# A sequence kernel's first stage: the encoding made four tiles at a time between the first groups of the embedding, its inputs loaded in slices, its loop written out

## The diff under test

The angles and sines are worked out for four tiles at a time: the first quarter ahead of group 1, and quarter n inside group n, for n of 1, 2 and 3. On VectorE a quarter's angles stand ahead of `encode(n + 1)`; on ScalarE its sines stand ahead of the taking out of Q of group n. The small scalar operations now stand ahead of the first angles. VectorE starts when three inputs are there instead of ten, x comes in three loads, and the biases have a wait of their own. The loop over pairs of groups is written out on all engines. GpSimd's work is the same.

```diff
--- before.py
+++ after.py
@@ -93,15 +93,17 @@
 
         spare = mem.attn[:, :, :, :].rearrange("p s t d -> p (s t d)")
         room = [spare[:, SEQ * i:SEQ * i + SEQ] for i in range(4)]
-        angle, turns, reduced = (room[i].rearrange("p (t f) -> p t f", f=P) for i in range(3))
+
+        QUARTERS = TPB // GT
+        angle, turns, reduced = (room[2][:, GT * P * i:GT * P * i + GT * P].rearrange("p (t f) -> p t f", f=P) for i in range(3))
         scal = sb("scal", [P, 8])
-
-
         x0T, qkf = (room[i].rearrange("p (j k t) -> p j k t", j=2, k=KD) for i in range(2))
         x0 = room[3].rearrange("p (j t d) -> p j t d", j=2, d=D)
         parts = sb("parts", [P, 2, 2, PARTS, KD, 512], F32R)
         pT, pQ, pK, pV = (ps(n, [P, KD, 512]) for n in ("pT", "pQ", "pK", "pV"))
-        x_in, c_in = sem("a_x_in"), sem("a_c_in")
+        angle_in, w_in, c_in = sem("a_angle_in"), sem("a_w_in"), sem("a_c_in")
+        x_in = [sem(f"a_x_in{i}") for i in range(3)]
+        X_LOADS = (0, GT), (GT, TPB), (TPB, TILES)
         dve_s = sem("a_dve")
         square_ready, root_ready = sem("a_square"), sem("a_root")
         angles_ready, enc_ready = sem("a_angles"), sem("a_enc")
@@ -115,9 +117,8 @@
         enc_v = mem.enc[:, :, :].rearrange("p t (f two) -> p t f two", two=2)
 
         def rounds(eng, pair_of_groups):
-
-            run_rounds(eng, pair_of_groups, GROUPS // 2 - 1)
-            pair_of_groups(GROUPS // 2 - 1)
+            for pair in range(GROUPS // 2):
+                pair_of_groups(pair)
 
         def is_final(pair, g):
             return isinstance(pair, int) and 2 * pair + g == GROUPS - 1
@@ -126,12 +127,17 @@
 
         @block.sync
         def _(sp):
-            for dst, src in ((pos, io.pos), (denom, io.powers), (mem.rby, io.rby),
-                             (mem.ident, io.ident), (wq, io.wq), (wk, io.wk), (wv, io.wv),
-                             (bv, io.bv), (bq, io.bq), (bk, io.bk)):
+            for dst, src in ((pos, io.pos), (denom, io.powers), (mem.rby, io.rby)):
+                sp.dma_start(dst[:], src).then_inc(angle_in, 16)
+            sp.dma_start(mem.ident[:], io.ident).then_inc(w_in, 16)
+            first, last = X_LOADS[0]
+            sp.dma_start(mem.xs[:, first:last, :], part_views(io.x)[:, first:last, :]).then_inc(x_in[0], 16)
+            for dst, src in ((wq, io.wq), (wk, io.wk), (wv, io.wv)):
+                sp.dma_start(dst[:], src).then_inc(w_in, 16)
+            for dst, src in ((bv, io.bv), (bq, io.bq), (bk, io.bk)):
                 sp.dma_start(dst[:], src).then_inc(c_in, 16)
-            sp.dma_start(mem.xs[:, 0:TPB, :], part_views(io.x)[:, 0:TPB, :]).then_inc(x_in, 16)
-            sp.dma_start(mem.xs[:, TPB:, :], part_views(io.x)[:, TPB:, :]).then_inc(x_in, 16)
+            for (first, last), there in zip(X_LOADS[1:], x_in[1:]):
+                sp.dma_start(mem.xs[:, first:last, :], part_views(io.x)[:, first:last, :]).then_inc(there, 16)
 
             def store(pair):
                 for g in range(2):
@@ -140,11 +146,12 @@
                     sp.wait_ge(p2, 4 * pair + 2 * g + 2)
                     for w, scratch in ((0, io.q_parts), (1, io.k_parts)):
                         for s in range(PARTS):
-                            dst = scratch[s, ds(b, 1), :, ds(512 * slot, 512)]
+                            dst = scratch[s, b:b + 1, :, 512 * slot:512 * slot + 512]
                             sp.dma_start(dst.rearrange("o (m p) t -> p (o m) t", p=P),
                                          parts[:, g, w, s, :, :].bitcast(F32)).then_inc(stored[g], 16)
 
-            run_rounds(sp, store, GROUPS // 2)
+            for pair in range(GROUPS // 2):
+                store(pair)
             for j in range(2):
                 sp.wait_ge(stored[j], 4 * 64)
 
@@ -164,10 +171,15 @@
 
         @block.scalar
         def _(act):
-            act.wait_ge(angles_ready, 1)
-            nc.scalar.activation(enc_v[:, :, :, 0], reduced, ACT.Sin).then_inc(enc_ready, 1)
-            act.wait_ge(angles_ready, 2)
-            nc.scalar.activation(enc_v[:, :, :, 1], turns, ACT.Sin).then_inc(enc_ready, 1)
+            def sines(quarter):
+                tiles = slice(GT * quarter, GT * quarter + GT)
+                act.wait_ge(angles_ready, 2 * quarter + 1)
+                nc.scalar.activation(enc_v[:, tiles, :, 0], reduced, ACT.Sin).then_inc(enc_ready, 1)
+                act.wait_ge(angles_ready, 2 * quarter + 2)
+                nc.scalar.activation(enc_v[:, tiles, :, 1], turns, ACT.Sin).then_inc(enc_ready, 1)
+
+            sines(0)
+            act.wait_ge(c_in, 3 * 16)
 
             def copy_x(n, g):
                 act.wait_ge(xT_ready, n)
@@ -178,6 +190,8 @@
             def pair_of_groups(pair):
                 for g in range(2):
                     n = 2 * pair + g + 1
+                    if n < QUARTERS:
+                        sines(n)
 
                     wait(act, p2, 2 * n - 2)
                     act.wait_ge(q_ready, n)
@@ -203,15 +217,13 @@
         @block.vector
         def _(dve):
             ch = Chain(dve, dve_s)
-            dve.wait_ge(c_in, 10 * 16)
+            dve.wait_ge(angle_in, 3 * 16)
             red, blue, yellow = (mem.rby[:, i:i + 1] for i in range(3))
             v = nc.vector
 
             ch.link(v.tensor_scalar(scal[:, 0:1], yellow, 0.1 * math.sin(0.5 * math.pi), 1.0, ALU.mult, ALU.add))
             ch.link(v.tensor_scalar(denom[:], denom[:], scal[:, 0:1], None, ALU.mult))
             ch.link(v.reciprocal(denom[:], denom[:]))
-            ch.link(v.tensor_tensor(angle, pos[:, :].unsqueeze(2).to_broadcast([P, TPB, P]),
-                                    denom[:, :].unsqueeze(1).to_broadcast([P, TPB, P]), ALU.mult))
 
             two_pi = 2 * math.pi
             c1 = float(np.float32(6.28125))
@@ -219,44 +231,55 @@
             c2 = math.floor(c2 * 2 ** 21) / 2 ** 21
             c3 = two_pi - c1 - c2
             magic = 1.5 * 2 ** 23
-            ch.link(v.tensor_scalar(turns, angle, 1 / two_pi, None, ALU.mult))
-            ch.link(v.tensor_scalar(turns, turns, magic, magic, ALU.add, ALU.subtract))
-            ch.link(v.scalar_tensor_tensor(reduced, turns, -c1, angle, ALU.mult, ALU.add))
-            ch.link(v.scalar_tensor_tensor(reduced, turns, -c2, reduced, ALU.mult, ALU.add))
-            ch.link(v.scalar_tensor_tensor(reduced, turns, -c3, reduced, ALU.mult, ALU.add))
             in_range = 3.1415925
-            v.tensor_scalar(reduced, reduced, in_range, -in_range, ALU.min, ALU.max).then_inc(angles_ready, 1)
-
-            dve.wait_ge(angles_ready, 1)
-            ch.link(v.tensor_scalar(turns, reduced, math.pi / 2, None, ALU.add))
-            ch.link(v.tensor_scalar(angle, turns, math.pi, None, ALU.is_gt))
-            ch.link(v.scalar_tensor_tensor(turns, angle, -two_pi, turns, ALU.mult, ALU.add))
-            v.tensor_scalar(turns, turns, in_range, -in_range, ALU.min, ALU.max).then_inc(angles_ready, 1)
+
+            def angles(quarter):
+                wait(dve, enc_ready, 2 * quarter)
+                ch.link(v.tensor_tensor(angle, pos[:, GT * quarter:GT * quarter + GT].unsqueeze(2).to_broadcast([P, GT, P]),
+                                        denom[:, :].unsqueeze(1).to_broadcast([P, GT, P]), ALU.mult))
+                ch.link(v.tensor_scalar(turns, angle, 1 / two_pi, None, ALU.mult))
+                ch.link(v.tensor_scalar(turns, turns, magic, magic, ALU.add, ALU.subtract))
+                ch.link(v.scalar_tensor_tensor(reduced, turns, -c1, angle, ALU.mult, ALU.add))
+                ch.link(v.scalar_tensor_tensor(reduced, turns, -c2, reduced, ALU.mult, ALU.add))
+                ch.link(v.scalar_tensor_tensor(reduced, turns, -c3, reduced, ALU.mult, ALU.add))
+                v.tensor_scalar(reduced, reduced, in_range, -in_range, ALU.min, ALU.max).then_inc(angles_ready, 1)
+
+                dve.wait_ge(angles_ready, 2 * quarter + 1)
+                ch.link(v.tensor_scalar(turns, reduced, math.pi / 2, None, ALU.add))
+                ch.link(v.tensor_scalar(angle, turns, math.pi, None, ALU.is_gt))
+                ch.link(v.scalar_tensor_tensor(turns, angle, -two_pi, turns, ALU.mult, ALU.add))
+                v.tensor_scalar(turns, turns, in_range, -in_range, ALU.min, ALU.max).then_inc(angles_ready, 1)
 
             ch.link(v.tensor_scalar(scal[:, 1:2], red, 0.1, 1.0, ALU.mult, ALU.add))
             ch.link(v.scalar_tensor_tensor(scal[:, 2:3], blue, 0.05, scal[:, 1:2], ALU.mult, ALU.add))
             ch.link(v.scalar_tensor_tensor(scal[:, 3:4], yellow, 0.15, scal[:, 2:3], ALU.mult, ALU.add))
             ch.link(v.tensor_scalar(scal[:, 4:5], red, 0.0, 1.0, ALU.mult, ALU.add))
             v.tensor_scalar(scal[:, 7:8], scal[:, 4:5], float(DK), None, ALU.mult).then_inc(square_ready, 1)
+            angles(0)
             dve.wait_ge(root_ready, 1)
             ch.link(v.tensor_tensor(mem.logit_scale[:, 0:1], scal[:, 3:4], scal[:, 5:6], ALU.mult))
```

(40 more changed lines are left out.)

## The computation

```python
ang = pos[:, None] / denom[None, :]          # 2048 positions, 128 frequencies
pe = pe.at[:, 0::2].set(jnp.sin(ang))
pe = pe.at[:, 1::2].set(jnp.cos(ang))
...
x = x + _pos_encoding(S, d, yellow)[None, :, :]   # 2 x 2048 x 256
Q, K, V = (proj(Wq, bq), proj(Wk, bk), proj(Wv, bv))
scale = jnp.sqrt(D_K * (1.0 + TENSION * red))
```

## The kernel as it stood

| what | value |
|---|---|
| time before, median | 3633.74 us |
| the profiled execution: its own time, its span | 3638.36 us, 3636.6 us |
| busy over the span: PE, DVE, ACT, POOL | 92%, 62%, 48%, 11% |
| `rby` issued at, landed after | 1.65 us, 2.4 us |
| angles of all tiles on DVE (11 operations) | 10.21 to 29.37 us |
| second sine on ACT | 29.40 to 31.44 us |
| first matmul of the turn of group 1 | 34.23 us |
| first Q matmul of groups 1, 2, 3, 4 | 37.31, 50.59, 61.78, 72.98 us |
| K matmuls, turn of the next group, V matmuls, in group 3 | 65.21, 68.65, 69.52 us |
| Q taken out, K taken out, x copied, parts made, in group 3 (ACT) | 65.47, 68.85, 70.00, 70.91 us |
| last V taken out | 130.57 us |
| first matmul of the attention | 148.34 us |
| granted clock of PE: 0 to 110 us, 150 to 190 us | 1.00, 0.50 |

### One profiled run, no edit

How to read it: one execution, slowest core, us unless ns; L and a number is a source line. 1 busy time by engine, 2 the same in 40 slices (tenths; PEclk the granted TensorE clock), 3 DMA queues, 4 the chain that set the end, 5 groups by cost and what they waited for, 6 DMA issues and landing times. The chain is left out here.

```text
span 3636.6 us, 53672 instructions
## 1 busy us (share of the span) xinstructions
PE 3363.2 (92%) x20436; PEld 2174.6 (60%) x20437; DVE 2246.4 (62%) x2705; ACT 1740.8 (48%) x3232; POOL 406.5 (11%) x474
## 2 busy tenths in 40 slices
PE   6699999999999999988994999999999998699996
PEld 3333333333333333325663899999999998466665
DVE  4588888888888888803996443344433442544445
ACT  3267777777777777743441222222222231222224
POOL 1000000000000000002320111111111110143331
PEclk9789999999999999958997999999999997699998
DMA  4601111122111111002000000000000003311114
GB/s 144 154 14 27 27 27 27 31 32 32 27 27 27 27 27 27 1 9 78 1 0 24 1 0 0 0 0 0 0 0 0 0 0 132 134 46 45 45 46 147
DMA packets 68491, 126.33 MB, mean 35 GB/s; under 512 B 12544, under 2 KB 43392, under 8 KB 64896
## 3 DMA queue, kind: packets, MB, share of 16 engines
q1 hardware_dynamic: 61440, 105.58, 12.4%
q0 software_dynamic: 6912, 18.88, 1.7%
HBM read 89.56 MB, written 34.60 MB: 34 GB/s over the span
## 5 line engine op out<-in xcount | busy, mean ns | idle before, releaser
L511 DVE TENSOR_REDUCE top<-search 128x2 f32<-128x1024 f32 x1024 | 1207.8, 1222 | 161.3 <-PE search L550 157.0
L497 ACT ACTIVATE probs<-scoresT 128x512 f32<-128x512 f32 x2048 | 1064.7, 603 | 353.8 <-PE scoresT L561 351.8
L561 PE MATMUL scoresT<-qst,kst 49*128 49x512 f32 x2048 | 760.1, 456 | 28.6 <-ACT probs L497 8.9
L561 PEld LDWEIGHTS scoresT<-qst,kst 49*128 49x128 f32 x2048 | 345.4, 189 | 680.9 <-ACT probs L497 598.8
L550 PE MATMUL search<-kst,qst 48*128 48x512 f32 x2048 | 630.3, 449 | 40.5 <-DMA kst<-k_parts 20.1
L575 PE MATMUL outT<-probs,vstage 128*32 128x512 f32 x4096 | 562.6, 622 | 1.2
L550 PEld LDWEIGHTS search<-kst,qst 48*128 48x128 f32 x2048 | 283.1, 190 | 79.3 <-DVE top L511 36.3
L458 POOL COPY vstage<-values 128x272 f32<-128x272 f32 x32 | 13.5, 425 | 1416.9 <-PE outT L575 1319.4
L1140 DVE COPY attn<-B 128x1024 f32<-128x1024 f32 x32 | 39.2, 1225 | 208.8 <-PE B L1265 208.8
L575 PEld LDWEIGHTS outT<-probs,vstage 128*32 128x32 f32 x4096 | 82.5, 109 | 138.9 <-issue 72.9
L1667 ACT ACTIVATE m_h<-m_h 128x512 f32<-128x512 f32 x72 | 45.3, 630 | 196.1 <-DVE m_h L1697 196.1
(11 more groups left out here) (283 smaller groups left out, 5262.4 us busy)
## 6 DMA issues: line engine op xcount, KB each, us to landing
kst<-k_parts SPq DMA_DIRECT2D x192, 128.0 KB, 5.0
qst<-q_parts SPq DMA_DIRECT2D x192, 64.0 KB, 4.2
e_w<-in_L_ffn_W SPq DMA_DIRECT2D x3, 4096.0 KB, 29.6
q_parts<-parts SPq DMA_DIRECT2D x16, 512.0 KB, 3.2
k_parts<-parts SPq DMA_DIRECT2D x16, 512.0 KB, 4.8
back<-y_rows SPq DMA_DIRECT2D x16, 512.0 KB, 8.9
xs<-in_L_attn_x SPq DMA_DIRECT2D x2, 2048.0 KB, 13.4
x_rows<-xs SPq DMA_DIRECT2D x1, 4096.0 KB, 14.5
```

The lines of the kernel that those rows point to most:

```text
L497: nc.scalar.activation(probs[:, kt % RING, b], bank_of(("keys", s, QB * kt + b))[:], ACT.Exp).then_inc(p_ready, 1)
L511: v.reduce_max(both, bank_of(("search", s, i))[:], AX.X).then_inc(two_used, 1)
L561: nc.tensor.matmul(bank_of(what)[:], kst[HALF * g:HALF * g + STACK + 1, s % RING, P * kt:P * kt + P], qst[HALF * g:HALF * g + STACK + 1, s ...
```

## Forecast, written ahead of the run

Until group 1 is encoded, a serial VectorE and ScalarE chain holds TensorE back; then TensorE sets the pace, 11.2 us a group. 20 minus 7 minus 6.6 takes some 6.5 us off, giving 3627 us, range 3617 to 3636.

## On the chip

Change in run time: -0.23%.

| | before | after |
|---|---|---|
| median of 22 runs each | 3639.23 us | 3629.11 us |
| lowest to highest | 3625.08 to 3643.99 us | 3621.86 to 3637.47 us |
| profiled execution: its own time, its span | 3638.36, 3636.6 us | 3621.86, 3620.0 us |
| busy PE, DVE, ACT, POOL | 92%, 62%, 48%, 11% | 93%, 62%, 48%, 11% |
| first turn on TensorE | 34.23 us | 21.29 us |

The ratio of the times is 0.9977, with a 95% interval of 0.9969 to 0.9986. Against 3639.2 us that is 8.4 us gained, with an interval of 5.1 to 11.3; the medians are 10.1 us apart, which lies inside it. The profiled execution of after happened to be the fastest of its 22, so the 16.6 us between the two spans overstate the change.

A forecast was written before the change was run, and what follows sets the result against it.

The forecast's parts named there:

- VectorE starts at about 4.1 us, when the third input has landed: At the kernel's start: VectorE would begin at about 4.1 us with three inputs, instead of 8.71 us with ten.
- A TENSOR_SCALAR of the first quarter waits for GpSimd, for 6 to 9 us: In the first angles on VectorE: one TENSOR_SCALAR would wait for the end of GpSimd's fills, costing 6 to 9 us.
- The first turn, 13 us sooner (20 minus 7): Before group 1: x0 ready at about 14 us instead of 34.1, 20 us sooner, less 7 for the GpSimd wait.
- Groups 2 and 3 are longer by 3.3 us each: In groups 2 and 3: x0 of the next group comes at 9.8 us, wanted after 7; 6.6 us lost together.
- this fall: In groups 2 and 3: gaps might lower TensorE's granted clock to 0.50, adding 22 us, time about 3649 us; slower 0.07.
- The written-out loop brings nothing: In the loop over groups: writing it out would gain nothing, as groups already follow each other without a gap.
- Everything behind the start shifts by the same amount, 6.5 us: After the start: the gain of some 6.5 us there would shift everything after it.

## Review

### Why the prediction was right, and where it was off

- **The main cause of the outcome.** The gain is small because most of what the start gains is lost again before the attention. The earlier start of VectorE and the quartered chain are worth 19.1 us at the first turn, 6.1 us of them are lost to GpSimd's fills of three tiles, for which VectorE waits (12.94 us are left), and groups 2 and 3 then give 8.7 us back. That leaves 4.73 us at the first matmul of the attention. The measured gain of the whole kernel is 8.4 us (5.1 to 11.3), and what lies beyond the 4.73 stays open (last point). Each loss was shown by taking it away: with the fills held back the first turn came 6.12 us sooner (15.17 instead of 21.29 us); with the angles of quarters 2 and 3 moved behind the encode the attention began 8.58 us sooner (135.03 instead of 143.61); and with both the kernel took 3612.68 us, a ratio of 0.9946 to the kernel before (0.9933 to 0.9960), where the change has 0.9977.
- **VectorE starts at about 4.1 us, when the third input has landed.** It started at 4.27. With this start alone in the old kernel the attention began 4.26 us sooner, and the ratio was 0.9974 (0.9963 to 0.9985), which can't be told from the 0.9977 of the whole change.
- **A TENSOR_SCALAR of the first quarter waits for GpSimd, for 6 to 9 us.** This was read from one row of before, a TENSOR_SCALAR of two elements that took 1.59 us beside a fill. It held in the main: not one but two of them waited, 1.6 and 4.5 us, 6.1 together, at the low end of what was forecast. The SCALAR_TENSOR_TENSORs in between took 0.69 us, with fills beside them or not. The Trainium skill, "SBUF — State Buffer", section "Who interferes with whom", states that a VectorE instruction in its two-port mode, which `tensor_scalar` can enter, and a GpSimd instruction block each other for the whole instruction, while a VectorE instruction with two inputs in SBUF contends only with a GpSimd instruction that reads SBUF. By that rule a fill, which only writes, stops the one kind and not the other, and the trace agrees: 4.93 against 0.69 us beside the same fill. The first of the two waits was longer than that rule has it: it lasted through a second fill (see the last section).
- **The first turn, 13 us sooner (20 minus 7).** It was 12.94. Two small errors cancel here, by luck: without the fills the turn comes 19.1 us sooner and not 20, since a quarter's eleven operations took 6.4 us and not 5.5 (21.31 to 27.68 us in group 1). A quarter of the elements costs more than a quarter of the time (0.43 us for 512, 1.23 for 2048). And the fills took 6.1 us and not 7.
- **Groups 2 and 3 are longer by 3.3 us each.** This term was mis-sized: they were longer by 5.73 and 2.97 us, 8.7 and not 6.6. The place and the reason were right: the encode of the next group starts 9.6 us into group 2 (47.13 against 37.55) and ends at 10.8, where TensorE wants it after 7. The forecast had the encode done 9.8 us into the group, which by its own figures makes a wait of 2.8 us and not of 3.3. TensorE's two idle times were 3.84 and 2.74 us, and that their sum of 6.58 hits the 6.6 is luck: the angles took 0.9 us longer than forecast, and in group 3 VectorE could begin them 1.4 us into the group (55.82 against 54.47), not 2.5. The rest is the clock. Behind the 3.84 us TensorE's granted clock fell to 0.50, its lower level (1.2 GHz of 2.4), and the matmuls at that level took 1.8 us more; with the angles behind the encode there was no idle time, and the clock stayed at 1.00. The prediction had named this fall, but as the way to a slower kernel, for two whole groups and at 22 us. The Trainium skill, "TensorE: Matmul & The Clock Gate", section "Part 1: The HAM clock gate", states that the array's clock is at 1.2 GHz once it has been idle for a while; the trace agrees, with a clock of 0.50 between 50 and 52 us, right behind the idle time.
- **The written-out loop brings nothing.** Four groups took 44.78 us before and after. At most the end of the stage is quicker: from the last group's Q to the attention it took 30.2 to 30.4 us in the four kernels with the loop written out, and 30.6 and 31.0 in the two with a loop.
- **Everything behind the start shifts by the same amount, 6.5 us.** The shift was 4.73 us, and the measured gain was 8.4 us (5.1 to 11.3). The forecast gain lies inside, but as a gain that was too large at the start and none behind it. The forecast time of 3627 us came within 2 us of the measured median, and that is luck too: it was worked out from 3633.74 us for the kernel before, which took 3639.23 over its 22 runs. That the gain at the start is multiplied on its way by 1.8, as 8.4 over 4.73 would have it, was ruled out: a shift of 18.7 us gave 19.6 us (14.5 to 24.3). A constant few microseconds on top were not. What differs most behind the start is the end of the attention, between the last search and the last output matmuls, and it does not follow the edits: 84.1 us before, 73.8 after, 84.1 with the fills held back, 87.3 with the angles moved, 75.1 with both, 73.8 with the early start alone. It does follow the moment at which the granted clock falls there. Worked out from windows of 4 us, it first falls some 14, 36, 17, 11, 34 and 36 us behind the start of the last search's reductions, in the same order of kernels: the later the fall, the shorter the stretch. These are the windows of the kernel before and of the changed one, each with the 4 us in which the clock falls first:

```profile
1540.00:1560.00 20.00, 17.52 (x84) 5.00 (x84) 1.78 (x3) 13.69 (x28) 0.00 (x0) 0.84 0.01 1
1560.00:1580.00 20.00, 18.10 (x66) 5.09 (x65) 0.92 (x3) 10.83 (x21) 0.00 (x0) 0.59 0.00 1
1580.00:1600.00 20.00, 18.40 (x60) 4.73 (x60) 0.00 (x0) 10.36 (x20) 0.00 (x0) 0.50 0.00 0
...
1552.00:1556.00 4.00, 3.49 (x14) 1.05 (x15) 0.00 (x0) 2.06 (x4) 0.00 (x0) 0.68 0.00 0
```

```profile
1540.00:1560.00 20.00, 16.45 (x89) 5.09 (x88) 0.00 (x0) 16.13 (x33) 0.00 (x0) 1.00 0.01 1
1560.00:1580.00 20.00, 17.31 (x81) 5.15 (x84) 0.92 (x3) 12.94 (x27) 0.00 (x0) 0.77 0.00 0
1580.00:1600.00 20.00, 18.40 (x60) 4.74 (x56) 0.00 (x0) 9.75 (x20) 0.00 (x0) 0.50 0.00 1
...
1568.00:1572.00 4.00, 3.24 (x17) 1.09 (x21) 0.00 (x0) 3.40 (x8) 0.00 (x0) 0.87 0.00 0
```

  In the kernel before, the clock falls between 1552 and 1556 us and comes back only briefly (the 0.59 of the second window); in the changed one it falls between 1568 and 1572. That stretch is 10.3 us of the 16.6 between the two profiled executions. Of the others, 4.25 us stood already at the last search, and some 2 come behind the attention. Within one kernel the mean granted clock goes with the time as well: of the 22 runs of the changed kernel, the three at 3637 us had 0.947, and the three below 3624 us had 0.952. Each kernel has one trace, so it stays open what sets the moment of the late fall, and whether a shift of 4 to 5 us makes it likelier to come late. The shifts of the change and of the early start alone, 4.73 and 4.26 us, lie just below the intervals of their measured gains, which begin at 5.1 and 5.5.

### What to carry to other kernels

When a long step on one engine is cut up and threaded into a pipeline, place the pieces behind the instruction that the busiest engine waits for next: the same angles one place later cost nothing, and in front of the encode they cost 8.7 us. Before moving VectorE's TENSOR_SCALARs forward, look at what GpSimd does at the new time, since a fill that was hidden can stop them until it ends (4.5 us here). And try the simplest part alone: waiting for three inputs instead of ten gave a ratio of 0.9974, the whole change 0.9977.

### What the runs showed of the hardware that was not expected

- A wait of VectorE on GpSimd spans fills that follow each other closely: the TENSOR_SCALAR issued at 7.78 us, during the fill of `values`, ended at 9.83, behind the next fill too (8.54 to 9.55 us). The same is seen in the kernel before, where `bqc`, issued at 31.13 us during the fill of `values`, ended at 32.72, behind that of `vstage` (31.69 to 32.71). Ahead of the third fill, `kst`, the program has GpSimd wait for a semaphore; that VectorE got in there is inferred from the order, not shown.
- Idle times of TensorE of much the same length had different ends: behind 3.84 us the granted clock fell in both kernels that had it (the changed one, and the one with the fills held back), behind 2.88 us it fell (fills held back), and behind 2.74 us (the changed kernel) it did not. On top of the wait itself that cost 0 in the one case and nearly 2 us in the others.
- The first eight Q matmuls, behind a long idle time, took 5.14 to 6.19 us in six kernels with the same instructions, against 3.60 later. The first of them stand 0.85 us apart and the later ones 0.43, though the profile gives the granted clock as 1.00 there: in this stretch the granted clock does not show what slows them. The Trainium skill, "TensorE: Matmul & The Clock Gate", section "Part 1: The HAM clock gate", states that the number of slow matmuls at the start varies from run to run of the same kernel; each kernel was profiled once here, so no run here shows it for one and the same kernel.
